# ScalarE's work grouped by table set, x loaded ahead of the weights, and two scan operations on GpSimd, in a macaron block of feed-forward and gated recurrence

**Trace summary.** How to read it: one execution, slowest core, us unless ns; L and a number is a source line. 1 busy time by engine, 2 the same in 40 slices (tenths; PEclk the granted TensorE clock), 3 DMA queues, 4 the chain that set the end, 5 groups by cost and what they waited for, 6 DMA issues and landing times.

```text
span 5475.5 us, 62980 instructions; the slowest of 8 cores (5472.8 to 5475.5 us)
## 1 busy us (share of the span) xinstructions
PE 4967.6 (91%) x21827; PEld 2188.9 (40%) x22272; DVE 2097.5 (38%) x3906; ACT 2337.9 (43%) x3219; POOL 14.2 (0%) x30
## 2 busy tenths in 40 slices
PE   5989888998989989899898998989989898998989
PEld 2434333443434434344343443434434343443434
DVE  3243343343433434234343343433434343343432
ACT  2254445336362363623535344363443635335262
POOL 0000000000000000000000000000000000000000
PEclk9999999999999999999999999999999999999999
DMA  8652342323223232232221332222222322222232
GB/s 199 155 157 90 114 141 100 100 85 114 79 85 108 93 108 85 69 108 102 98 93 70 100 108 93 93 95 83 100 100 85 115 78 100 100 85 94 84 119 105
DMA packets 78644, 559.89 MB, mean 102 GB/s; under 512 B 9472, under 2 KB 9472, under 8 KB 11008
## 3 DMA queue, kind: packets, MB, share of 16 engines
q1 hardware_dynamic: 74592, 528.57, 27.9%
q0 software_dynamic: 3744, 27.26, 3.1%
HBM read 522.24 MB, written 60.82 MB: 106 GB/s over the span
## 4 chain that ended last, share of the span: by engine, by line
PE 76%; ACT 14%; issue 8%; DMA 1%; another core or an unknown queue 1%; DVE 0%; ACTq 0%; SPq 0%; DVEq 0%
PE ps L398 73%; ACT L522 3%; ACT sf_t L535 2%; ACT sf_t L522 2%; ACT q_t L542 2%; ACT L535 2%; ACT L542 2%; PE ps L433 2%; PE ps L436 1%; ACT si_t L526 1%; DMA x_t<-x 1%; ACT q_t L540 1%; ACT hb_t L469 1%; ACT hc_t L552 0%
## 5 line engine op out<-in xcount | busy, mean ns | idle before, releaser
L398 PE MATMUL ps<-xn_t,wslot 128*128 128x512 bf16 x10033 | 2319.6, 387 | 213.4 <-ACT sf_t L522 116.4
L398 PE MATMUL ps<-hb_t,wslot 128*128 128x512 bf16 x8032 | 1792.3, 379 | 10.2 <-ACT hb_t L469 1.8
L398 PEld LDWEIGHTS ps<-xn_t,wslot 128*128 128x128 bf16 x10240 | 1007.9, 99 | 1497.4 <-issue 346.0
L476 DVE SCALAR_TENSOR_TENSOR x_t<-ps,x_t 128x512 f32<-128x512 f32 x1024 | 707.8, 691 | 1931.2 <-PE ps L398 1842.7
L469 ACT ACTIVATE hb_t<-ps,b_t 128x512 bf16<-128x512 f32 x1024 | 690.8, 686 | 1723.9 <-PE ps L398 1662.9
L398 PEld LDWEIGHTS ps<-hb_t,wslot 128*128 128x128 bf16 x8192 | 800.7, 98 | 971.0 <-issue 9.6
L398 PE MATMUL ps<-xc_t,wslot 128*128 128x512 bf16 x2006 | 527.4, 418 | 210.4 <-ACT hc_t L552 107.8
L430 ACT ACTIVATE sf_t<-x_t 128x512 bf16<-128x512 f32 x384 | 232.4, 625 | 641.7 <-DVE x_t L565 350.2
L398 PEld LDWEIGHTS ps<-xc_t,wslot 128*128 128x128 bf16 x2048 | 204.7, 104 | 527.4 <-issue 338.1
L506 DVE SCALAR_TENSOR_TENSOR xc_t<-xa_t,wcf_t,xc_t 128x512 bf16<-128x512 bf16 x384 | 282.2, 749 | 9.0 <-DVE xatail_t L511 0.4
L529 DVE TENSOR_TENSOR si_t<-si_t,xc_t 128x512 bf16<-128x512 bf16 x128 | 54.4, 425 | 562.4 <-ACT si_t L526 374.2
(11 more groups left out here) (49 smaller groups left out, 1645.4 us busy)
## 6 DMA issues: line engine op xcount, KB each, us to landing
wslot<-w_s SPq DMA_DIRECT2D x264, 1024.0 KB, 5.9
wslot<-win_s SPq DMA_DIRECT2D x60, 1024.0 KB, 5.9
wslot<-wg_s SPq DMA_DIRECT2D x60, 1024.0 KB, 5.9
x_t<-x SPq DMA_DIRECT2D x30, 1024.0 KB, 9.5
wslot<-wo_s SPq DMA_DIRECT2D x30, 1024.0 KB, 5.9
xout<-x_t SPq DMA_DIRECT2D x30, 1024.0 KB, 5.9
wslot<-w POOLq DMA_DIRECT2D x16, 1024.0 KB, 16.2
w_s<-wslot SPq DMA_DIRECT2D x16, 1024.0 KB, 19.6
```

Source lines behind the costliest of these rows:

```text
L398: e.matmul(ps[b][:], l, r, start=st, stop=sp, skip_group_check=True),
L476: prog.comp(V, lambda e, b=b, xs=xs: e.scalar_tensor_tensor(xs, ps[b][:], 0.5, xs, ALU.mult, ALU.add), reads=("ps%d" % b, xk), writes=(xk, ...
```

**Starting point.**

- time, median of 3 runs: 5524.42 us (5479.22 to 6229.58)
- profiled execution: 5477.06 us, span 5475.5 us on the slowest core
- TensorE matmul: 4967.6 us busy (91%), 22,272 weight loads
- ScalarE: 2337.9 us busy (43%)
- VectorE: 2097.5 us busy (38%)
- GpSimd: 14.2 us busy, 30 instructions
- chain that ended last: 76% TensorE, 14% ScalarE, 8% issue
- mean granted TensorE clock: 0.963 to 0.967 on the eight cores

**Computes.**

```python
x = x + 0.5 * ffn(layernorm(x))          # x: (32, 2048, 1024) float32
x = x + hawk(layernorm(x))
x = x + 0.5 * ffn(layernorm(x))

def ffn(x):                              # 1024 -> 4096 -> 1024
    return relu(x @ w1 + b1) @ w2 + b2

def hawk(x):
    gate, xa = split(x @ w_in.T)
    xc = causal_depthwise_conv(xa, w_conv, 4 taps) + b_conv
    forget, inp = split(xc @ w_gates.T + b_gates)
    alpha = exp(-8 * softplus(forget_base) * sigmoid(forget))
    u = sqrt(1 - alpha**2 + 1e-6) * sigmoid(inp) * xc
    h_t = alpha_t * h_(t-1) + u_t        # along each sequence
    return (gelu(gate) * h) @ w_out.T
```

**Modification.** Four things change. The scheduler knows which table set a ScalarE function needs and adds 1.3 us to the start of an operation whose set isn't the present one; `after` adds an order that only the scheduler sees. In `recurrence` the first Exp is ordered behind the last sigmoid of the gates, each Exp behind the one before, and every Square and Sqrt behind the last Exp; their priority goes from 2 to 1. The carry goes from ScalarE, and the product of gate and state from VectorE, to GpSimd. At the start, the first tile of x is loaded in 8 parts before the constants, the first weight block waits for the sixth part, the second tile of x waits for the first weight block, and the first visit does the up-projections of both tiles before the down-projections.

```diff
 # Prog.order
...
+                        t = self.ops[i]["tab"]
+                        if t is not None and t != table:
+                            s += TABLE
...
 # hawk_gates: both sigmoids get tab="sig"; it returns the last one
...
-    def recurrence(t):
+    def recurrence(t, last):
         for c in range(KC):
-            prog.comp(A, lambda e, c=c: e.activation(
+            last = prog.comp(A, lambda e, c=c: e.activation(
                           sf_t[:, c, :], sf_t[:, c, :], AF.Exp, scale=c2_t[:, c:c + 1]),
-                      reads=("sf:%d" % c, "c2"), writes=("sf:%d" % c,), dur=0.63, prio=2)
+                      reads=("sf:%d" % c, "c2"), writes=("sf:%d" % c,), dur=0.63, prio=1, tab="exp", after=(last,))
         for c in range(KC):
             i = c % 2
             prog.comp(A, lambda e, c=c, i=i: e.activation(q_t[:, i, :], sf_t[:, c, :], AF.Square),
-                      reads=("sf:%d" % c,), writes=("q%d" % i,), dur=0.55, prio=2)
+                      reads=("sf:%d" % c,), writes=("q%d" % i,), dur=0.55, prio=1, after=(last,))
             prog.comp(A, lambda e, i=i: e.activation(q_t[:, i, :], q_t[:, i, :], AF.Sqrt, scale=-1.0,
                                                      bias=one6_t[:, 0:1]),
-                      reads=("q%d" % i, "one6"), writes=("q%d" % i,), dur=0.65, prio=2)
+                      reads=("q%d" % i, "one6"), writes=("q%d" % i,), dur=0.65, prio=1, tab="sqrt", after=(last,))
...
-            prog.comp(A, lambda e, c=c, i=i: e.activation(hc_t[:, c:c + 1], hh_t[:, i, TS - 1:TS], AF.Copy),
+            prog.comp(G, lambda e, c=c, i=i: e.tensor_copy(hc_t[:, c:c + 1], hh_t[:, i, TS - 1:TS]),
                       reads=("hh%d" % i,), writes=("hc:%d" % c,), dur=0.2)
-            prog.comp(V, lambda e, c=c, i=i: e.tensor_tensor(gg_t[:, c, :], gg_t[:, c, :], hh_t[:, i, :],
+            prog.comp(G, lambda e, c=c, i=i: e.tensor_tensor(gg_t[:, c, :], gg_t[:, c, :], hh_t[:, i, :],
                                                              ALU.mult),
-                      reads=("gg:%d" % c, "hh%d" % i), writes=("gg:%d" % c,), dur=0.69)
+                      reads=("gg:%d" % c, "hh%d" % i), writes=("gg:%d" % c,), dur=1.3)
...
+    def visit(q, tiles, paired=False, got=None):
+
+        s1, s2 = got or (fetch("w1", q), fetch("w2", q))
+        if paired:
+            his = [up_proj(q, s1, t) for t, _ in tiles]
+            for (t, first), hi in zip(tiles, his):
+                down_proj(s2, t, hi, first)
+        else:
+            for t, first in tiles:
+                down_proj(s2, t, up_proj(q, s1, t), first)
...
-    x_load(0, 4)
-    x_load(1)
+    x0 = x_load(0, 8)
+    constants()
     layer_norm(0)
+    state["hold"] = x0[5:6]
+    s1 = fetch("w1", 0)
+    x1_hold = (state["cast"],)
+    s2 = fetch("w2", 0)
+    x_load(1, hold=x1_hold)
     layer_norm(1)
     for q in range(NQ):
-        visit(q, [(0, q == 0), (1, q == 0)])
+        visit(q, [(0, q == 0), (1, q == 0)], paired=(q == 0), got=(s1, s2) if q == 0 else None)
...
             if q == 0:
-                hawk_gates(m)
-                recurrence(m)
+                recurrence(m, hawk_gates(m))
```

More of the change, by code:

```diff
@@ L31 @@
 DMA_FIXED = 2.0
+TABLE = 1.3
 DMA_RATE = 200.0e3
@@ L50, in __init__, with _record @@
         self.group = 0
-    def _record(self, eng, fn, reads, writes, kind, dur, prio, queue=None, nbytes=0, grp=None):
+    def _record(self, eng, fn, reads, writes, kind, dur, prio, queue=None, nbytes=0, grp=None,
+                tab=None, after=()):
         opid = len(self.ops)
         op = dict(id=opid, eng=eng, fn=fn, kind=kind, queue=queue, need_tok=False,
-                  dur=dur, prio=prio, nbytes=nbytes, grp=grp)
+                  dur=dur, prio=prio, nbytes=nbytes, grp=grp, tab=tab, after=set(after))
         deps = set()
@@ L74, in _record, with comp, dma @@
         return opid
-    def comp(self, eng, fn, reads=(), writes=(), dur=0.5, prio=1):
-        return self._record(eng, fn, reads, writes, "comp", dur, prio)
+    def comp(self, eng, fn, reads=(), writes=(), dur=0.5, prio=1, tab=None, after=()):
+        return self._record(eng, fn, reads, writes, "comp", dur, prio, tab=tab, after=after)
     def mm(self, fn, reads, writes, grp, prio):
         return self._record("tensor", fn, reads, writes, "comp", 0.2159, prio, grp=grp)
-    def dma(self, eng, queue, fn, reads=(), writes=(), nbytes=0, prio=1):
-        return self._record(eng, fn, reads, writes, "dma", 0.5, prio, queue=queue, nbytes=nbytes)
+    def dma(self, eng, queue, fn, reads=(), writes=(), nbytes=0, prio=1, hold=()):
+        opid = self._record(eng, fn, reads, writes, "dma", 0.5, prio, queue=queue, nbytes=nbytes)
+        self.ops[opid]["deps"] |= set(hold)
+        return opid
     def final_wait(self, eng, keys):
@@ L92, in order @@
         for op in self.ops:
-            deps = set(op["deps"])
-            op["all"] = deps
+            deps = op["deps"] | op["after"]
             left[op["id"]] = len(deps)
@@ L106, in order @@
         pipe = {q: 0.0 for q in self.qsem}
+        table = None
         lane_end = {q: [0.0] * self.NLANE for q in self.qsem}
@@ L180, in order @@
             else:
+                if op["tab"] is not None:
+                    table = op["tab"]
                 end = start + op["dur"]
@@ L329, in build_nc @@
     EV = 0
[L332 to L336, removed]
     prog.comp(V, lambda e: e.memset(ones_t[:], 1.0), writes=("ones",), dur=0.2)
@@ L339, in build_nc, with constants @@
     prog.comp(V, lambda e: e.memset(one6_t[:], 1.000001), writes=("one6",), dur=0.1)
-    prog.comp(V, lambda e: e.tensor_scalar(b2h_t[:], b2_t[:], 0.5, None, ALU.mult),
-              reads=("b2",), writes=("b2h",), dur=0.2)
+    def constants():
+        for name, tile, hb in (("b2", b2_t, b2_h), ("fb", fb_t, fb_h), ("b1", b1_t, b1_h),
+                               ("bconv", bconv_t, bconv_h), ("bg", bg_t, bg_h),
+                               ("wcf", wcf_t, wcf_h)):
+            prog.dma("sync", "qs", lambda e, t=tile, h=hb: e.dma_start(out=t[:], in_=h[:]),
+                     writes=(name,), nbytes=4096)
+        prog.comp(V, lambda e: e.tensor_scalar(b2h_t[:], b2_t[:], 0.5, None, ALU.mult),
+                  reads=("b2",), writes=("b2h",), dur=0.2)
     def decay_constants():
@@ L363, in build_nc @@
     HALF = WCOLS // 2
-    state = dict(item=0, bank=0, grp=0, hb=0)
+    state = dict(hold=(), item=0, bank=0, grp=0, hb=0)
     fetched = set()
@@ L377, in fetch @@
                 s32 = w_h[kind][idx][:, h * HALF:(h + 1) * HALF]
-                prog.dma(G, "qg", lambda e, d=dst, s=s32: e.dma_start(out=d, in_=s),
-                         writes=(key,), nbytes=2 << 20)
+                state["cast"] = prog.dma(
+                    G, "qg", lambda e, d=dst, s=s32: e.dma_start(out=d, in_=s),
+                    writes=(key,), nbytes=2 << 20, hold=state["hold"])
                 prog.dma("sync", "qs", lambda e, d=s16, s=dst: e.dma_start(out=d, in_=s),
@@ L400, in group, with x_load @@
         return b
-    def x_load(t, parts=2):
+    def x_load(t, parts=2, hold=()):
         j, w = t % NXB, KC // parts
+        ids = []
         for h in range(parts):
-            prog.dma("sync", "qs",
+            ids.append(prog.dma(
+                "sync", "qs",
                      lambda e, d=x_t[j][:, h * w:(h + 1) * w, :].rearrange("p a b -> p (a b)"),
@@ L409, in x_load @@
                      writes=tuple("x%d:%d" % (j, c) for c in range(h * w, (h + 1) * w)),
-                     nbytes=(2 << 20) // parts)
+                     nbytes=(2 << 20) // parts, hold=hold))
+        return ids
     def x_store(t, parts=2):
@@ L447, in layer_norm @@
         prog.comp(A, lambda e: e.activation(ex2_t, ex2_t, AF.Ln),
-                  reads=("sf:3",), writes=("sf:3",), dur=0.63)
+                  reads=("sf:3",), writes=("sf:3",), dur=0.63, tab="ln")
         prog.comp(A, lambda e: e.activation(rstdb_t, ex2_t, AF.Exp, scale=-0.5),
-                  reads=("sf:3",), writes=("sf:4", "rstdb"), dur=0.63)
+                  reads=("sf:3",), writes=("sf:4", "rstdb"), dur=0.63, tab="ln")
         for c in range(KC):
@@ L455, in layer_norm @@
                       reads=("xn%d:%d" % (j, c), "rstdb", "sf:4"), writes=("xn%d:%d" % (j, c),), dur=0.43)
[L457 to L482, removed]
@@ new lines, in up_proj @@
+    def up_proj(q, j1, t):
+        j = t % NXB
+        hi = state["hb"] % 2
+        state["hb"] += 1
+        hb = hb_t[hi]
+        for mm in range(KC):
+            b = group(j1, mm, xn_t[j], "xn%d:%%d" % j)
+            bi = q * KC + mm
+            prog.comp(A, lambda e, b=b, mm=mm, bi=bi, hb=hb: e.activation(
+                          hb[:, mm, :], ps[b][:], AF.Relu, bias=b1_t[:, bi:bi + 1]),
+                      reads=("ps%d" % b, "b1"), writes=("hb%d:%d" % (hi, mm),), dur=0.6, prio=EV)
+        return hi
@@ new lines, in down_proj @@
+    def down_proj(j2, t, hi, first):
+        j = t % NXB
```

(28 more changed lines are left out.)

**Outcome.** Change in run time: -9.7%.

The kernel became faster: the ratio of its time to the time before is 0.9035, interval [0.8934, 0.9137]. The profiled execution took 4965.4 us (span 4963.8 us, against 5475.5 us before); forecast were 4945 us, 4885 to 5050.

A forecast was written before the change was run, and what follows sets the result against it. The prediction took ScalarE, with its table reloads, to bound the gates, and TensorE nearly everywhere else. It summed 5477 - 389 (waits) - 130 (clock) - 20 (start) + 10 (new exposure) to about 4945 us, range 4885 to 5050.

The forecast's parts named there:

- The gates become TensorE-bound: In the gates: two sigmoids per chunk run during 3.4 us of matmuls; about three table loads per stage remain of 32.
- 389 us of waits and 130 us of lower clock: In the gates: TensorE's 389.4 us of waits for sigmoids and carry return, plus 130 us of the lower clock with them.
- 10 us of new exposure in one-tile visits: One-tile visits (27.6 us) and the layer norms behind them were said to cost perhaps 10 us anew.
- 20 us from the start: At the start: x before the weights and two up-projections before the first down-projection give an estimated 20 us.
- GpSimd's product, put at twice VectorE's 0.687 us, stays below the visit's time: Recurrence behind the next visit's matmuls: product, without a row, at twice 0.687 us, stays below 27.6 or 55.2 us.
- the forecast's way to a slower kernel: GpSimd takes about 12 us per chunk, 96 us against 55 of matmuls in most stages; near 5680 us; slower 0.02.

**Why the prediction was right.**

**The main cause is the table loads of ScalarE in the gates.** The change took 512 loads of 1.283 us in the recurrence and its gates down to 48. That they were the cost, and not the order of the work, was shown by giving the old kernel one table set for these functions, with every engine's order kept: 4904.8 us instead of 5475.5 us, and a chunk on ScalarE of 3.39 us instead of 8.94 us, against 3.45 us of matmuls. That the batches carry the gain of the change was shown by making them alone: 4971.1 us, against 4963.8 us for the whole change. Whether the scheduler's load cost or the added order alone would have made the batches was not tested.

**The gates become TensorE-bound: right.** In a two-tile stage of the changed kernel TensorE does 232 weight loads in 50 us, the full rate, while the recurrence runs beside it; such a stage went from 336.1 to 300.4 us.

**389 us of waits and 130 us of lower clock come back, 519 us: right in kind, too small.** With the loads gone and nothing moved (the old kernel with one table set), the 16 stages shortened by 573.5 us: 464 in the 13 two-tile stages and 109 in the three others. TensorE's waits for the sigmoids and the carry, 389.4 us, were gone from its list altogether, and 14.1 us of waits for Relus with them. The mis-sized term is the clock, put at 130 us without a row to size it: TensorE was busy for 4798.4 us instead of 4967.6 us, 169 us less for the same number of matmul records (21,827), at a mean granted clock of 0.998 instead of 0.963. In the gates of the second stage the clock had been 0.86, with 99 weight loads in 50 us; without table loads the stretch with the same gates reads (columns as in the stretches of the result):

```profile
600.00:650.00 50.00, 49.79 (x228) 22.67 (x232) 27.16 (x38) 32.53 (x57) 0.00 (x0) 1.00 0.44 152
```

In the changed kernel TensorE's busy time fell by 146 us only, because the one-tile stages lost some clock anew.

**10 us of new exposure in one-tile visits: this step was mis-sized, and it hides the first error.** In the first two stages and the last, 27.6 us of matmuls (a visit with one tile) stand behind the gates. The changed kernel gained 37 us in them, where the old order without loads gained 109 us: 72 us were given back, and not 10. The prediction held GpSimd's product alone against the visit and never added up the recurrence that was moved. In the first stage it runs from Exp's table load at 392.56 us to the end of GpSimd's last product at 426.31 us, 33.7 us, which is longer than the visit. It also starts late: the scheduler adds 1.3 us to an Exp, ScalarE is idle only 1.04 us between two Relus, so each Relu of the up-projection goes first, and half of the visit is over when the load for Exp begins (the Relus began at 379.77 us). The output projection then waits for VectorE's scans and GpSimd's products, 39.3 us of named waits, all of them in these three stages, and its matmuls run at a granted clock of 0.50, half of full speed, in stretches:

```profile
415.00:425.00 10.00, 1.99 (x4) 0.32 (x3) 7.92 (x7) 1.86 (x3) 7.58 (x8) 0.50 0.00 0
```

This line is from the changed kernel's first stage, with three weight loads in 10 us. Two parts of the 72 us were measured. With the scheduler's assumed load cost at 0.9 instead of 1.3 us (4952.0 us in all) the three stages took 19 us less, so that much is the late start; with carry and product taken back from GpSimd they took 8 to 9 us less. If the two add up, which was not tested, some 45 us are left. They go with the recurrence itself, 8 chunks one after the other on VectorE behind the gates, 2.7 us each; in the old order without loads the scans run between the gates' matmuls (in the second stage the first scan starts at 610.54 us, and the sigmoids last until 632 us). This rest was not taken apart by an experiment.

**20 us from the start: half of it in the two traces.** TensorE begins earlier (80 weight loads in the first 50 us instead of 7), but then waits again, as the chain that ended last in the changed kernel's start shows (start us, us):

```profile
13.05 24.41 DMA wslot<-w
...
37.96 28.67 DMA x_t<-x
```

The second tile of x is asked for only when the first weight block has landed, and arrives at 66.6 us; the first 100 us hold 186 weight loads instead of 139, and 47 of them are 10 us.

**GpSimd's product, put at twice VectorE's 0.687 us, stays below the visit's time: right, apart from a few us.** The part on GpSimd alone, in the old kernel, left the time where it was (5486.3 us beside 5478.4 us on the same chip), and with it taken out the changed kernel took 4954.0 us instead of 4963.8 us. The named wait for the carry, 107.8 us, turned into waits for the sigmoids when the carry moved. The 12 us per chunk of the forecast's way to a slower kernel, which no row had shown, did not appear; product and carry took 1.503 and 0.546 us.

In sum, 5475.5 - 573.5 + 72.2 - 10.3 is 4963.9 us. The forecast's own sum (5477 - 389 - 130 - 20 + 10, which is 4948) had 54 us too little coming back, 62 us too little given back, and 10 us too much from the start. The mechanism was right, but that the number came within 20 us is luck, since two errors of some 60 us cancelled; either of them alone would still have left the time inside the range.

**What to carry to other kernels.**

Where functions of several table sets alternate per chunk on ScalarE, count the loads, at the 1.3 to 1.4 us that each took here, and set ScalarE's time for a chunk against the chunk's matmuls. Work that is batched out of a loop needs other work to hide behind: for each stage, set the length of what is moved, from the time at which it can really start, against the matmuls that remain. A wait named after a small instruction in a full queue (here the carry) moves to the next one when that instruction is taken away.

**What the runs showed of the hardware.**

A table load costs ScalarE its own duration and about 0.1 us more. In the kernel before, the next activation begins 0.02 us after the load ends (664.84 + 1.28 to 666.14 us). Taking four loads out of a chunk made it 5.55 us shorter, 1.39 us each. A likely part of the difference: without a load between them, the next activation often begins about 0.1 us before the one before has ended (612.24 us, against 611.67 + 0.67), while in the listing of the kernel before a load begins only when the activation ahead of it has ended. The Trainium skill, "ScalarE: Activation LUTs", section "What ACT_TABLE_LOAD costs", gives 1283 ns for the load, which the trace agrees with, and a drain of about 1380 ns beside it, which this trace does not show: it leaves no room for one between the queued instructions.

VectorE's scan and GpSimd's product slow each other down. First the kernel before with GpSimd's part alone, where the scan takes 1284 ns as it does without GpSimd, then the changed kernel, where product and carry run beside the scans (mean ns behind the busy time):

```profile
L548 DVE TENSOR_TENSOR_SCAN hh_t<-sf_t,hc_t,si_t 128x512 f32<-128x512 f32 x128 | 164.3, 1284 | 16.5 <-DVE si_t L545 6.2
...
L554 POOL TENSOR_TENSOR gg_t<-gg_t,hh_t 128x512 bf16<-128x512 bf16 x128 | 148.4, 1160 | 0.2 <-POOL hc_t L552 0.2
L552 POOL COPY hc_t<-hh_t 128x1 f32<-128x1 f32 x128 | 23.5, 183 | 4823.9 <-DVE hh_t L548 4823.9
```

```profile
L574 DVE TENSOR_TENSOR_SCAN hh_t<-sf_t,hc_t,si_t 128x512 f32<-128x512 f32 x128 | 214.9, 1698 | 17.8 <-POOL hc_t L578 13.5
...
L580 POOL TENSOR_TENSOR gg_t<-gg_t,hh_t 128x512 bf16<-128x512 bf16 x128 | 192.4, 1503 | 0.0
...
L578 POOL COPY hc_t<-hh_t 128x1 f32<-128x1 f32 x128 | 69.9, 546 | 4190.0 <-DVE hh_t L574 4190.0
```

The scan goes from 1284 to 1698 ns, the product from 1160 to 1503 ns and the carry from 183 to 546 ns. The Trainium skill, "SBUF — State Buffer", section "Who interferes with whom", says that a VectorE instruction with two SBUF inputs contends with a GpSimd instruction that reads SBUF; the scan reads two SBUF tensors, and the trace agrees.
